# Moving the residual add and the second LayerNorm ahead of the expert accumulate in a staged attention, MLP and MoE kernel

## The chip, the core and the metric

One Trainium2 chip, of which one core is used. The kernel is written by hand in Bass: each engine has its own instruction stream, and the streams meet only at semaphores. The metric is the device time of one execution in microseconds (us). The kernel before took 1235.48 us (median of 3 runs, 1235.32 to 1239.31).

## The reference

Input is x of shape (4, 2048, 256), that is 8192 rows of 256. Two residual blocks follow each other.

```python
x = x + _L0_attn_ref(_layernorm(x), ...)
x = x + _L0_ffn_ref(_layernorm(x), ...)

# attention block: LayerNorm, q/k/v, elu+1 features, products per token over the heads
kv = einsum('bhnd,bhne->bnde', fk, v);  qkv = einsum('bhnd,bnde->bhne', fq, kv)
attn = qkv / (einsum('bhnd,bnd->bhn', fq, fk.sum(axis=1)) + 1e-06)
x = q_x + attn @ wo + bo
h = gelu(_ln(x, ln2_w, ln2_b) @ fc_w + fc_b)        # 256 -> 1024
return x + (h @ proj_w + proj_b)                     # 1024 -> 256

# second block: 2 of 8 experts for each batch entry, chosen from the mean over its 2048 rows
gates = softmax(top-2 of (x.mean(axis=1) @ gate_w.T + gate_b))
expert_out = gelu(einsum('bsd,eod->beso', x, expert_w) + expert_b)
return einsum('be,beso->bso', gates, expert_out)
```

## The kernel before

The 8192 rows are cut into 16 tiles of 512 rows. A tile passes through short stages with names of one or two letters. One program step handles one stage each of up to eight different tiles (a software pipeline); `LAG` says by how many steps a stage is behind the load of its tile. The lists `FULL` and `HEAD` give the order of the stages in a step, and every engine walks the same list, taking from each stage what it has to do there. `HEAD` is the step that also holds the gate of a batch entry (stage G). A wait's semaphore value is counted from the same lists (`INC`, `at`), so that moving a stage in a list moves all its waits.

The steps that have all the stages named below are 7 to 15 (`HEAD` in 7, 11 and 15, `FULL` in 8, 9, 10, 12, 13 and 14). Step 16 has them too, without the front of the pipeline. Step 17 has them without B0 and B9. Steps 2 to 6 have A2, R, B0, H and B9, but no expert stages yet. Steps 18 to 22 have only expert stages (of the ones below).

The stages at the end of a step, which the change touches, in the order of the list before:

- **A2** (tile i-2): TensorE multiplies the attention output with `w_o` into the two PSUM banks `ps`. VectorE adds them to `x1` (L741), takes the statistics (L622, L626, L745); GpSimd takes the power -0.5 of the variance (L458, `rs`).
- **F1** (tile i-7): TensorE multiplies `zT` with the first chosen expert into `pq` (L871); ScalarE takes gelu into `feat_v` (L579); VectorE scales it into `acc` (L813).
- **R** (tile i-2): VectorE normalizes `x1` into `hn` (L632). GpSimd then adds `x1` to its slot of `x_sb` (L464), which the MLP's end reads in the next step (JA, L757).
- **F3** (tile i-7): TensorE, second expert into `pq`; ScalarE, gelu into `xhT` (L579).
- **B0** (tile i-1): TensorE computes the first attention scores into `ps` (L926); VectorE masks them into `am` (L701).
- **F4** (tile i-7): VectorE adds the scaled second expert to `acc` (L819).
- **H** (tile i-2): TensorE transposes `hn` into `pt` (L859), ScalarE copies it to `hT` (L528), VectorE computes what the rounding left out (L724).
- **FX**: more experts than two, only when a gate ties; with these inputs it costs a load of a register and a branch.
- **B9** (tile i-1): more scores into `ps` (L926) and more masks (L701). TensorE waits here for the two masks of B0.
- **F2** (tile i-7): TensorE transposes `acc` into the banks `pj` (L1052), VectorE adds the residual (L836), and the result is stored. TensorE waits here for both `acc` of F4.

The next step begins, for TensorE, with **M1**: the first matmuls of the MLP of tile i-2 (L963), which read `hT`. TensorE works in program order, so a wait in F2 also holds M1.

On ScalarE the gelu of F1 waits until the `acc` of the tile before is complete; the gelu of F3 has the same wait with the value reduced by two (`-NC * e`), so that it doesn't wait for the two `acc` of F1 in its own step.

Of the kernel before, what the change touches and what calls it, by code (L numbers as in the profile page):

```python
# [8 lines left out]
H, HD = 16, 16  # L9
# [3 lines left out]
P = 128  # L13
NC = D // P
# [6 lines left out]
XRING = 4  # L21
# [24 lines left out]
LAG = {"L": 0, "DS": 0, "D1": 0, "X": 0, "D2": 0, "K0": 1, "K1": 1, "VL": 1, "VT": 1, "B0": 1, "B9": 1, "Y": 2, "N": 2, "A2": 2, "R": 2,  # L46
       "H": 2, "J7": 3, "JA": 3, "XS": 4, "J2": 4, "Z": 4, "E": 4, "F1": 7, "F3": 7, "F4": 7, "FX": 7, "XL": 7, "F2": 7}
FULL = ["L", "XS", "M1", "VL", "K0", "J2", "Y", "M2", "DS", "M3", "Z", "D1", "M4", "XL", "X", "J7", "JA", "E", "VT", "N", "D2", "K1", "A2",
        "F1", "R", "F3", "B0", "F4", "H", "FX", "B9", "F2"]
HEAD = ["L", "XS", "M1", "VL", "K0", "J2", "Y", "M2", "DS", "M3", "Z", "D1", "M4", "XL", "E", "X", "J7", "JA", "G", "VT", "N", "D2", "K1", "A2",  # L50
        "F1", "R", "F3", "B0", "F4", "H", "FX", "B9", "F2"]


def of_round(r):
# [4 lines left out]
def rounds(name):  # L59

    out = {}
    for r in range(ROUNDS):
        c, b = {
            "pq_full0": (1, 0), "pq_free0": (1, 0), "pq_full1": (1, 0), "pq_free1": (1, 0), "rest_ready": (2, 0),
            "pt_free0": (0, r % 2 == 0), "pt_free1": (0, r % 2 == 1), "am_used": (0, 1),
            "ps_full0": (0, 2 * (r < ROUNDS - 1)), "ps_free0": (0, 2 * (r < ROUNDS - 1)),
            "ps_full1": (0, 2 * (r < ROUNDS - 1)), "ps_free1": (0, 2 * (r < ROUNDS - 1)),
            "nd_out": (0, 16 * (r == ROUNDS - 1)), "num_in": (0, 48 * (r == ROUNDS - 1)),
        }[name]
        out.update({f"B{r + 1}": int(b), f"C{r + 1}": c, f"M{r + 1}": int(b) + c})  # L70
    return out
# [24 lines left out]
    "kq_in0": {"K0": 192}, "kq_in1": {"K1": 192}, "v_in": {"VL": 32 * NQ},  # L96
    "nd_out": rounds("nd_out"), "num_in": rounds("num_in"),
    "attnT_ready": {"N": 1},
    "y_ready": {"Y": 1}, "yb_ready": {"Y": 1}, "s_ready": {"P": 1, "R": 1},
    "h_ready": {"R": 1}, "rest_ready": rounds("rest_ready"), "h_round": {"H": NC},  # L100
    "z_ready": {"Z": 1},
    "pool_ready": {"G": 1}, "logit_ready": {"G": 1}, "gexp_ready": {"G": 1}, "gate_ready": {"G": 1},
# [11 lines left out]
class Place:  # L114
# [6 lines left out]
    def at(self, name, more=0):  # L121

        value = self.base.get(name, 0) + more
        for index, rate in self.rates:
            if rate.get(name, 0):
                value = index * rate[name] + value
        return value
# [62 lines left out]
def build(nc, x, wqkv, wo, fcw, pjw, gw, ew, eb, cols, rows, ident_d, mask_d, out):  # L190
# [7 lines left out]
    with ctx:  # L198
        def sb(name, shape, dt=f32):
            return ctx.enter_context(nc.sbuf_tensor(name, shape, dt))  # L200
# [23 lines left out]
        x_sb = sb("x_sb", [P, XRING, SUB, D])  # L224
# [80 lines left out]
        def waiter(eng, own=False):  # L305

            def wait(name, value):
                if not isinstance(value, int) or value > 0:
                    eng.wait_ge(S[name], value)
                    if own and not isinstance(value, int):  # L310
                        eng.sem_inc(held, 1)
            return wait
# [103 lines left out]
        @block.gpsimd  # L416
        def _(pool):
            wait = waiter(pool)
            nc.gpsimd.memset(mhalf[:, :], -0.5).then_inc(const_done, 1)
            nc.gpsimd.memset(vd[:, :], 0.0).then_inc(const_done, 1)  # L420

            nc.gpsimd.memset(vb[:, :, :], 1.0).then_inc(const_done, 1)
            nc.gpsimd.memset(held_act[:, :], 0.0).then_inc(const_done, 1)
            nc.gpsimd.memset(zero[:, :], 0.0).then_inc(const_done, 1)
            for j in range(NQ):
                nc.gpsimd.memset(den_eps[32 * j:32 * (j + 1)], DEN_EPS).then_inc(const_done, 1)
                pool.wait_ge(const_done, 6 + 2 * j)
                nc.gpsimd.memset(den_eps[32 * j:32 * j + HD], 0.0).then_inc(const_done, 1)
            pool.wait_ge(const_done, 5 + 2 * NQ)
            pool.wait_ge(w_in[3], 16)  # L430


            pool.sem_inc(S["s_ready"], 1)
            pool.sem_inc(S["acc_ready"], 1)
            pool.sem_inc(S["out_stored"], 16)
            for name in ("x_mm", "x_ge", "x_sum"):
                pool.sem_inc(S[name], 1)
            pool.sem_inc(S["xw_in"], 16)
            pool.sem_inc(S["chosen_in"], 16)

            def rows_of(lo):
                return row[:, lo:lo + D].unsqueeze(1).broadcast_to([P, SUB, D])

            def run(p):
                at = p.at
                if p.stage == "DS":
                    wait("var_ready", at("var_ready", 1))
                    nc.gpsimd.tensor_tensor(rs1[:, p.t % RING], var2[:, :, :],
                                            mhalf[:, :].rearrange("p (a s) -> p a s", a=2), ALU.pow).then_inc(S["rstd_ready"], 1)
                if p.stage == "Y":  # L450
                    wait("y_ready", at("y_ready", 1))
                    nc.gpsimd.tensor_tensor(x1[:, :, :], x1[:, :, :], rows_of(0), ALU.add).then_inc(S["yb_ready"], 1)

                    slot = x_sb[:, p.t % XRING]
                    nc.gpsimd.tensor_tensor(slot, slot, rows_of(D), ALU.add).then_inc(S["pool_chain"], 1)
                if p.stage == "A2":
                    wait("var_ready", at("var_ready", 1))
                    nc.gpsimd.tensor_tensor(rs[:, :], var2[:, 0], mhalf[:, 0:SUB], ALU.pow).then_inc(S["rstd_ready"], 1)  # L458
                if p.stage == "R":
                    slot = x_sb[:, p.t % XRING]  # L460
                    wait("h_ready", at("h_ready", 1))
                    wait("pool_chain", at("pool_chain"))
                    pool.sem_inc(held, 1)
                    nc.gpsimd.tensor_tensor(slot, slot, x1[:, :, :], ALU.add).then_inc(S["s_ready"], 1)  # L464
                if p.stage == "J2":
                    wait("varz_ready", at("varz_ready", 1))
                    nc.gpsimd.tensor_tensor(rsz[:, :], varz[:, :], mhalf[:, 0:SUB], ALU.pow).then_inc(S["rstdz_ready"], 1)

            walk(pool, run)


        @block.scalar
        def _(act):
            wait = waiter(act)
# [3 lines left out]
            def run(p):  # L478
                at = p.at
# [75 lines left out]
                if p.stage == "G":  # L555
# [7 lines left out]
                    for n in range(TOP):  # L563
                        e = act.value_load(choice_i[0:1, n:n + 1], min_val=0, max_val=E - 1)
                        act.dma_start(w_e[:, n], ew[:, e]).then_inc(S["chosen_in"], 16)
                        act.dma_start(b_e[:, n], eb[:, e]).then_inc(S["chosen_in"], 16)
                if p.stage in ("F1", "F3"):

                    if p.stage == "F3":
                        nc.scalar.activation(held_act[:, 1:2], held_act[:, 0:1], ACT.Gelu)  # L570

                    e = 0 if p.stage == "F1" else 1
                    if e == 0:
                        wait("v_out", at("v_out"))
                    wait("chosen_in", at("chosen_in"))
                    wait("acc_ready", at("acc_ready", -NC * e))
                    for m in range(NC):
                        wait(f"pq_full{m}", at(f"pq_full{m}", 1))
                        nc.scalar.activation((ge, ge3)[e][:, m], pq[m][:, :], ACT.Gelu,  # L579
                                             bias=b_e[:, e, m:m + 1]).then_inc(S[f"pq_free{m}"], 1)  # L580
                if p.stage == "FX":
# [9 lines left out]
                    with act.Else():  # L591
                        act.sem_inc(S["x_ge"], 2 * E)

            walk(act, run)


# [504 lines left out]
```

## Time and profile before

| | |
|---|---|
| median of 3 runs | 1235.48 us |
| the profiled execution | 1239.31 us, of which the span is 1237.5 us |
| TensorE (PE) busy | 1073.0 us, 87% of the span |
| VectorE (DVE) busy | 772.0 us, 62% |
| ScalarE (ACT) busy | 528.7 us, 43% |
| GpSimd (POOL) busy | 190.0 us, 15% |
| chain that ended last | PE 56%, DVE 16%, issue 9%, DMA 9%, ACT 7% |
| mean granted TensorE clock | 0.907 |

The profiled execution is the slowest of the three, 3.83 us (0.3%) over the median. The span is from the first to the last instruction; 1.8 us lie around it. A full step takes about 67 us.

In the rows below PE is TensorE, DVE is VectorE, ACT is ScalarE, POOL is GpSimd. L458 is line 458 of the kernel before.

### The profile page before, as it was taken

Reading aid. Unit: us, or ns where it says so; the run is one execution under the profiler, and the core shown is the slowest. Engines: PE = TensorE matmul, PEld = TensorE weight load, DVE = VectorE, ACT = ScalarE, POOL = GpSimd, SP = SyncE. Lnnn points to the kernel's source line nnn. Section 1 sums busy time; section 2 is a strip of 40 time slices with the busy share of each in tenths; the row PEclk is TensorE's granted clock in tenths of the full one; section 3 lists DMA queues with packets and bytes.
Section 4 is the critical chain, followed back from the end, with each engine's and each line's share of the span. In section 5 each row is a group of like instructions: output and inputs, shape, how many; then the busy total and the mean of one; then the engine's idle time right before and its main releaser. Section 6 shows DMA issues by size and latency. Waiting matters only on the chain.

```text
span 1237.5 us, 21621 instructions
## 1 busy us (share of the span) xinstructions
PE 1073.0 (87%) x7112; PEld 792.3 (64%) x7112; DVE 772.0 (62%) x1692; ACT 528.7 (43%) x835; POOL 190.0 (15%) x113
## 2 busy tenths in 40 slices
PE   6656897979797999999998999999999998796856
PEld 3344665758585858676775858676776767584623
DVE  1464656565666677676766586766767674656333
ACT  2413343545445453636354444636354454232322
POOL 1010202112121212030301212120302012121000
PEclk9758797979797999999898989999899999898969
DMA  4893928475655767584747566674838585311023
GB/s 166 173 185 98 174 87 175 119 161 124 140 139 138 152 149 167 153 174 126 182 120 179 119 153 140 162 166 140 179 109 184 145 181 134 86 52 60 17 75 113
DMA packets 242509, 170.06 MB, mean 137 GB/s; under 512 B 177040, under 2 KB 218256, under 8 KB 240144
## 3 DMA queue, kind: packets, MB, share of 16 engines
q1 hardware_dynamic: 235792, 158.80, 55.1%
q10 hardware_dynamic: 6656, 10.50, 2.4%
q8 instruction: 32, 0.52, 0.2%
q14 instruction: 29, 0.24, 0.1%
HBM read 93.75 MB, written 75.50 MB: 137 GB/s over the span
## 4 chain that ended last, share of the span: by engine, by line
PE 56%; DVE 16%; issue 9%; DMA 9%; ACT 7%; SPq 1%; POOL 1%; DVEq 1%; ACTq 0%; POOLq 0%
PE pq L963 13%; PE pj L949 10%; PE ps L926 9%; PE pq L871 7%; PE pt L935 5%; DMA nd<-scratch_nd 4%; DMA scratch_nd<-ot 4%; DVE nd L728 3%; DVE am L701 3%; PE pq L908 2%; DVE acc L819 2%; PE ps L1006 2%; PE ps L908 2%; PE pj L1052 2%; PE pt L908 1%
## 5 line engine op out<-in xcount | busy, mean ns | idle before, releaser
L717 DVE TENSOR_TENSOR hidden<-xhT,hidden 128x512 fp32r<-128x512 f32 x128 | 104.0, 812 | 215.2 <-ACT hidden L542 215.1
L541 ACT ACTIVATE xhT<-pq,col 128x512 f32<-128x512 f32 x128 | 88.0, 688 | 333.2 <-PE pq L963 332.9
L963 PE MATMUL pq<-hT,w_fc 128*128 128x512 f32 x768 | 220.3, 426 | 4.9 <-issue 3.1
L949 PE MATMUL pj<-w_pj,hidden 128*128 128x256 f32 x1536 | 213.4, 288 | 2.7 <-DVE hidden L717 2.7
L949 PEld LDWEIGHTS pj<-w_pj,hidden 128*128 128x128 f32 x1536 | 190.8, 188 | 17.3 <-DVE hidden L717 3.7
L926 PE MATMUL ps<-kq 48*128 48x128 f32 x1024 | 155.2, 434 | 35.1 <-DVE am L701 18.5
L926 PEld LDWEIGHTS ps<-kq 48*128 48x128 f32 x1024 | 133.8, 329 | 76.2 <-issue 47.6
L701 DVE TENSOR_TENSOR am<-ps,mask 128x512 f32<-128x512 f32 x256 | 163.9, 681 | 22.3 <-PE ps L926 21.5
L963 PEld LDWEIGHTS pq<-hT,w_fc 128*128 128x128 f32 x768 | 146.6, 204 | 35.2 <-issue 4.8
L871 PE MATMUL pq<-zT,w_e 128*128 (+1 forms) x256 | 116.8, 605 | 9.6 <-DMA b_e<-in_eb 7.3
L458 POOL TENSOR_TENSOR rs<-var,mhalf 128x4 f32<-128x4 f32 x16 | 18.5, 1159 | 559.3 <-DVE var L745 559.3
L548 ACT ACTIVATE ot<-pt,den_eps 128x512 f32<-128x512 f32 x64 | 78.4, 1225 | 33.4 <-PE pt L935 33.3
L871 PEld LDWEIGHTS pq<-zT,w_e 128*128 128x128 f32 x256 | 47.6, 193 | 67.3 <-issue 53.3
L935 PE MATMUL pt<-am,vb 128*32 128x128 f32 x2048 | 78.6, 301 | 10.0 <-DVE am L701 9.7
L542 ACT ACTIVATE hidden<-pq,col 128x512 fp32r<-128x512 f32 x128 | 87.0, 680 | 0.0
L728 DVE RECIPROCAL nd<-nd 128x512 f32<-128x512 f32 x16 | 53.6, 3352 | 50.9 <-DMA nd<-scratch_nd 50.9
L935 PEld LDWEIGHTS pt<-am,vb 128*32 128x32 f32 x2048 | 59.5, 120 | 36.8 <-issue 29.4
L1006 PE MATMUL ps<-w_o,hT 128*128 128x256 f32 x384 | 58.6, 314 | 26.3 <-DVE hT L731 21.1
L1006 PEld LDWEIGHTS ps<-w_o,hT 128*128 128x128 f32 x384 | 52.8, 210 | 34.1 <-DVE hT L731 22.4
L908 PE MATMUL pq<-xhT,w_qkv 128*128 128x512 f32 x128 | 64.8, 654 | 2.5 <-ACT xhT L485 1.8
L908 PE MATMUL pt<-xhT,w_qkv 128*128 128x512 f32 x128 | 57.5, 592 | 0.0
L908 PE MATMUL ps<-xhT,w_qkv 128*128 128x512 f32 x128 | 57.5, 592 | 0.0
(114 smaller groups left out, 1263.9 us busy)
## 6 DMA issues: line engine op xcount, KB each, us to landing
kq<-scratch_q SPq DMA_DIRECT2D x192, 128.0 KB, 3.6
kq<-scratch_k SPq DMA_DIRECT2D x192, 128.0 KB, 4.6
scratch_q<-hidden SPq DMA_DIRECT2D x32, 512.0 KB, 4.6
scratch_k<-hidden SPq DMA_DIRECT2D x32, 512.0 KB, 6.1
scratch_nd<-ot SPq DMA_DIRECT2D x16, 1024.0 KB, 3.9
nd<-scratch_nd SPq DMA_DIRECT2D x48, 256.0 KB, 3.4
x_sb<-in_x SPq DMA_DIRECT2D x16, 512.0 KB, 4.7
scratch_v<-feat_v ACTq DMA_DIRECT2D x16, 512.0 KB, 2.8
```

What stands on the lines that cost most here:

```text
L541: nc.scalar.activation(gelub[:, u], pq[u][:, :], ACT.Gelu, bias=b_fc[:, m:m + 1])
L542: nc.scalar.activation(hidden[:, m % SLOTS, 0], pq[u][:, :], ACT.Gelu, bias=b_fc[:, m:m + 1]).then_inc(S[f"pq_free{u}"], 1)
L701: nc.vector.tensor_tensor(am[:, 2 * b + h].rearrange("p (g n) -> p g n", n=P), ps[b][:, :].rearrange("p (g n) -> p g n", n=P), mask[:, :]. ...
L717: nc.vector.tensor_tensor(hidden[:, m % SLOTS, 1], gelub[:, u], hidden[:, m % SLOTS, 0].bitcast(f32), ALU.subtract).then_inc(S["rest_ready ...
L728: link(nc.vector.reciprocal(den, den))
L871: last = nc.tensor.matmul(pq[m][:, :], w[:, c, P * m:P * (m + 1)], zT[:, p.t % RING, c], start=(c == 0), stop=(c == NC - 1))
L908: last = nc.tensor.matmul(bank[:, :], w_qkv[:, j // NC, c, P * (j % NC):P * (j % NC + 1)], xhT[:, c], start=(c == 0), stop=(c == NC - 1))
L926: last = nc.tensor.matmul(ps[j // 2][:, P * g:P * (g + 1)], group(kd, j, g), group(qd, j, g), start=True, stop=True)
L935: last = nc.tensor.matmul(pt[r % 2][32 * j:32 * j + 32, P * g:P * (g + 1)], vb[:, GG * j + RG * r + g], am[:, j, P * g:P * (g + 1)], start ...
L949: last = nc.tensor.matmul(pj[u][:, D * s:D * (s + 1)], hidden[:, m % SLOTS, a, lo:lo + P], w_pj[:, b, m], start=(m == 0 and n == 0 and s = ...
L963: last = nc.tensor.matmul(pq[m % 2][:, :], w_fc[:, b, c, P * m:P * (m + 1)], hT[:, a, c], start=(n == 0), stop=(n == len(order) - 1))
L1006: last = nc.tensor.matmul(ps[u][:, D * s:D * (s + 1)], attnT[:, a, c, lo:lo + P], w_o[:, b, c], start=(c == 0 and n == 0), stop=(c == NC - ...
```

## The change

In both lists stage R now stands ahead of F1, and H ahead of F4. On GpSimd the add of L464 moves from R into A2: it stands right behind the power, and waits for the two adds of L741 (`ps_free0`, `ps_free1`) instead of for `hn` (`h_ready`). On ScalarE the gelu of F3 now waits for the full count of `acc_ready`, which holds the two `acc` of F1 of the same step.

```diff
 FULL = [..., "D2", "K1", "A2",
-        "F1", "R", "F3", "B0", "F4", "H", "FX", "B9", "F2"]
+        "R", "F1", "F3", "B0", "H", "F4", "FX", "B9", "F2"]
 HEAD = [..., "D2", "K1", "A2",
-        "F1", "R", "F3", "B0", "F4", "H", "FX", "B9", "F2"]
+        "R", "F1", "F3", "B0", "H", "F4", "FX", "B9", "F2"]
...
-    "y_ready": {"Y": 1}, "yb_ready": {"Y": 1}, "s_ready": {"P": 1, "R": 1},
+    "y_ready": {"Y": 1}, "yb_ready": {"Y": 1}, "s_ready": {"P": 1, "A2": 1},
...
                 if p.stage == "A2":
+                    slot = x_sb[:, p.t % XRING]
                     wait("var_ready", at("var_ready", 1))
                     nc.gpsimd.tensor_tensor(rs[:, :], var2[:, 0], mhalf[:, 0:SUB], ALU.pow).then_inc(S["rstd_ready"], 1)
-                if p.stage == "R":
-                    slot = x_sb[:, p.t % XRING]
-                    wait("h_ready", at("h_ready", 1))
+                    for b in range(2):
+                        wait(f"ps_free{b}", at(f"ps_free{b}", 1))
                     wait("pool_chain", at("pool_chain"))
                     pool.sem_inc(held, 1)
                     nc.gpsimd.tensor_tensor(slot, slot, x1[:, :, :], ALU.add).then_inc(S["s_ready"], 1)
...
-                    wait("acc_ready", at("acc_ready", -NC * e))
+                    wait("acc_ready", at("acc_ready"))
```

The instructions of TensorE and of SyncE stand in the same order as before. VectorE, from the statistics of A2 to FX, in step 16 (the loop steps have the same order with register instructions between):

```order
 L745 TENSOR_SCALAR var<-mv 128x4 [waits dve_chain]
+L632 TENSOR_SCALAR hn<-x,mv,rs 128x256 [waits lo_ready,rstd_ready]
+L632 TENSOR_SCALAR hn<-x,mv,rs 128x256 x3
 L813 TENSOR_SCALAR acc<-feat_v,gtop 128x512 [waits pq_free0,gate_ready]
 L813 TENSOR_SCALAR acc<-feat_v,gtop 128x512 [waits pq_free1]
-L632 TENSOR_SCALAR hn<-x,mv,rs 128x256 [waits lo_ready,rstd_ready]
-L632 TENSOR_SCALAR hn<-x,mv,rs 128x256 x3
 L701 TENSOR_TENSOR am<-ps,mask 128x512 [waits ps_full0,f_ready]
 L701 TENSOR_TENSOR am<-ps,mask 128x512 [waits ps_full1]
+L724 TENSOR_TENSOR hT<-pt,hT 128x512 [waits h_round] x2
 L819 SCALAR_TENSOR_TENSOR acc<-xhT,gtop,acc 128x512 [waits acc_ready,pq_free0]
 L819 SCALAR_TENSOR_TENSOR acc<-xhT,gtop,acc 128x512 [waits acc_ready,pq_free1]
-L724 TENSOR_TENSOR hT<-pt,hT 128x512 [waits h_round] x2
```

The four `hn` moved ahead of the two `acc` of F1, so that these now stand between `hn` and the masks of B0; the two `hT` moved ahead of the two `acc` of F4.

GpSimd in a `FULL` step (A2 and R; the power is L458 before and L459 after):

```order
 L448 TENSOR_TENSOR rs<-var,mhalf 128x8
 L309 ISA
-L458 TENSOR_TENSOR rs<-var,mhalf 128x4 [waits var_ready]
-L464 TENSOR_TENSOR x_sb<-x_sb,x 128x1024 [waits h_ready,pool_chain]
+L459 TENSOR_TENSOR rs<-var,mhalf 128x4 [waits var_ready]
+L309 ISA
+L464 TENSOR_TENSOR x_sb<-x_sb,x 128x1024 [waits pool_chain,ps_free0,ps_free1]
```

The two instructions stay neighbours; what the second waits for has changed from `hn` to the adds of L741.

## Rows read from the trace of the kernel before

**Rows 1.** The page: busy time of each engine, share of the span, instructions.
```profile
PE 1073.0 (87%) x7112; PEld 792.3 (64%) x7112; DVE 772.0 (62%) x1692; ACT 528.7 (43%) x835; POOL 190.0 (15%) x113
```

**Rows 2.** Waits: engine and line, waited for, us in total, times, longest.
```profile
DVE hn L632 <- POOL rs L458: 10.1, 14, 1.1
...
PE pj L1052 <- DVE acc L819: 18.3, 16, 1.8
```

**Rows 3.** Timeline, end of step 8 (FULL): start, length in us, engine, line, [idle before].
```profile
523.73 0.88 DVE L813 TENSOR_SCALAR acc<-feat_v,gtop 128x512 f32<-128x512 f32 x2
...
523.83 1.25 POOL L458 TENSOR_TENSOR rs<-var,mhalf 128x4 f32<-128x4 f32 x1 [33.80 <-DVE var L745]
525.12 1.38 DVE L632 TENSOR_SCALAR hn<-x,mv,rs 128x256 f32<-128x256 f32 x4 [0.50 <-POOL rs L458]
525.35 1.21 PE L926 MATMUL ps<-kq 48*128 48x128 f32 x8
525.45 0.69 ACT L579 ACTIVATE xhT<-pq,b_e 128x512 f32<-128x512 f32 x1 [1.03 <-PE pq L871]
526.59 1.29 DVE L701 TENSOR_TENSOR am<-ps,mask 128x512 f32<-128x512 f32 x2
...
526.72 2.39 POOL L464 TENSOR_TENSOR x_sb<-x_sb,x 128x1024 f32 x1 [1.64 <-DVE hn L632]
527.35 1.08 ACT L528 ACTIVATE hT<-pt 128x512 fp32r<-128x512 f32 x2 [1.21 <-PE pt L859]
527.80 2.65 DVE L819 SCALAR_TENSOR_TENSOR acc<-xhT,gtop,acc 128x512 f32<-128x512 f32 x2
...
528.18 1.21 PE L926 MATMUL ps<-kq 48*128 48x128 f32 x8 [0.42 <-DVE am L701]
530.37 1.28 DVE L724 TENSOR_TENSOR hT<-pt,hT 128x512 fp32r<-128x512 f32 x2
530.61 1.97 PE L1052 MATMUL pj<-ident,acc 128*128 128x128 f32 x8 [1.23 <-DVE acc L819]
...
532.23 2.47 PE L963 MATMUL pq<-hT,w_fc 128*128 128x512 f32 x6
```

**Rows 4.** Line 458, all 16: duration min/median/max in ns, first and last start.
```profile
L458 POOL TENSOR_TENSOR rs<-var,mhalf x16: 1006/1197/1259, 127.4 to 1131.4; 128x4 f32<-128x4 f32 x16
```

**Rows 5.** Timeline: GpSimd beside other VectorE work in step 9, and F4 of step 14.
```profile
543.69 1.11 POOL L467 TENSOR_TENSOR rsz<-varz,mhalf 128x4 f32<-128x4 f32 x1 [14.58 <-DVE varz L764]
...
544.03 1.38 DVE L632 TENSOR_SCALAR x<-x_sb,mv,rs 128x256 f32 x4 [0.42 <-issue]
...
937.95 1.84 DVE L819 SCALAR_TENSOR_TENSOR acc<-xhT,gtop,acc 128x512 f32<-128x512 f32 x1
```

**Rows 6.** Timeline, end of step 7 (HEAD).
```profile
461.14 2.38 POOL L464 TENSOR_TENSOR x_sb<-x_sb,x 128x1024 f32<-128x1024 f32 x1 [1.62 <-DVE hn L632]
...
463.55 1.53 DVE L819 SCALAR_TENSOR_TENSOR acc<-xhT,gtop,acc 128x512 f32<-128x512 f32 x2
...
465.21 1.09 PE L1052 MATMUL pj<-ident,acc 128*128 128x128 f32 x8 [0.22 <-DVE acc L819]
...
466.34 1.66 PE L963 MATMUL pq<-hT,w_fc 128*128 128x512 f32 x6
```

**Rows 7.** Stretches of steps 7 and 8: busy by engine, granted PE clock, DMA share, GB/s.
```profile
458.00:468.00 10.00, 9.30 (x50) 6.08 (x52) 8.02 (x18) 3.02 (x6) 3.59 (x2) 1.00 0.68 155
523.00:533.00 10.00, 8.24 (x40) 6.02 (x39) 9.29 (x22) 2.46 (x4) 3.64 (x2) 0.88 0.71 156
```

**Rows 8.** Timeline: F2 in steps 16 and 17, and two rows of step 21.
```profile
1074.64 1.09 PE L1052 MATMUL pj<-ident,acc 128*128 128x128 f32 x8 [0.21 <-DVE acc L819]
...
1137.97 1.09 PE L1052 MATMUL pj<-ident,acc 128*128 128x128 f32 x8 [1.84 <-DVE acc L819]
...
1217.90 0.49 DVE L813 TENSOR_SCALAR acc<-feat_v,gtop 128x512 f32<-128x512 f32 x1 [1.23 <-ACT feat_v L579]
...
1218.90 0.69 ACT L579 ACTIVATE xhT<-pq,b_e 128x512 f32<-128x512 f32 x1 [0.94 <-PE pq L871]
```

## The prediction

> **What bounds the kernel now.** I read the page first: TensorE is busy for 87% of the span, more than any other engine [rows 1]. So what counts is where TensorE waits, and the view of the waits comes next. At the end of every expert tile it waits in F2 for the `acc` of F4, 16 times, 18.3 us in all, and VectorE waits for GpSimd's power ahead of `hn`, 14 times, 10.1 us in all [rows 2]. The third view is the timeline of one step's end [rows 3]. There the reader is to see who holds whom. TensorE does the scores of B0 until 526.56, and waits 0.42 us for the masks before the scores of B9. It then waits 1.23 us for `acc` before F2, and M1 follows without a gap. M1 also needs `hT`, which ends at 531.65 and is not late (M1 starts at 532.23). So in a full step the last thing that holds TensorE is `acc`, not `hT`.
>
> The same rows show one loss that the change aims away: the first `acc` of F4 meets GpSimd's add (526.72 to 529.11). The pair takes 2.65 us there, and 1.53 us in step 7, where the add is over before it starts [rows 3, 6]. The first one alone still took 1.84 us in step 14 [rows 5]; it is so in the six FULL steps.
>
> **The change part by part.** I work out step 8 [rows 3] and put every instruction at its new place.
>
> *The power and `hn`.* The power took 1.25 us beside the `acc` of F1, and the shortest of all 16 took 1.006 us [rows 3, 4]. With F1 behind it, I take 1.01: it ends at 524.84 and not 525.08. `hn` starts at 524.87 and ends at 526.25, 0.25 us earlier. TensorE doesn't profit: its B0 ends at 526.56 anyway, and only then come the transposes of H.
>
> *GpSimd's add* has no wait left and starts behind the power, at about 524.9, for 2.38 us, to 527.27. Does it hold the four `hn`, which run at the same time? No row shows an L632 beside a long add. The nearest: the same instruction form beside the power of L467 took its usual 1.38 us for four [rows 5], but that power reads only four numbers for each partition. Four of them take 1.38 us, 0.35 us for 256 elements each; two masks, which read one stream from PSUM and go beside the add unhindered, take 1.29 us, 0.65 us for 512. The pace is the same, so `hn` looks like an instruction that reads one stream. Bounds: 0 and the whole overlap, 2.4 us. I take 0.
>
> *The `acc` of F1* would start at 526.17, while the add runs. Two take 0.88 us, 0.44 us for 512 elements [rows 3], against the masks' 0.65: less time than one element at a time would need at the masks' pace, and the power beside it took 0.24 us longer. I take it that it is held by the add as the `acc` of F4 is. That one ended 0.55 us after the add: 527.80, plus half of 1.53, plus the pair's lengthening of 1.12, is near 529.68, and the add ended at 529.11. An `acc` of F1, which goes nearly twice as fast, ends about 0.3 us after it: 527.56, the second 527.97. Bounds: end at 527.05 (not held), or 527.97.
>
> The Trainium skill ("SBUF — State Buffer", section "Who interferes with whom") has a rule for this: a VectorE instruction with two SBUF inputs, or one in a mode that uses both ports, excludes a reading GpSimd instruction for the whole of its length and whoever starts first has the ports, while one with a single SBUF input outside those modes is not touched. The trace agrees for F4 (1.84 us in step 14 against 0.77 in step 7) [rows 5, 6]. By that rule the add's new place trades one stall for another.
>
> *B0's masks* then run 527.90 to 529.18 (before 526.59 to 527.88), and the scores of B9, 0.30 us behind them, 529.48 to 530.69. TensorE idles 1.3 us more there, but this is inside the next wait.
>
> *ScalarE's gelu of F3*, at 523.74 and 525.45 before, now waits for both `acc` of F1, until 528.15. Two at a pitch of 0.58 end at 529.43; queued behind them on ScalarE are the two copies of H, 529.35 to 530.43 (before 527.35 to 528.43), and VectorE's `hT` waits for these: 529.98 to 531.27. Only then comes F4: two `acc` without the add beside them, 1.53 us [rows 6], 531.2 to 532.7. F2 starts 0.16 us behind them, at 532.87. Before it started at 530.61. **FULL step: +2.26 us**, six times, 13.6 us.
>
> *HEAD steps*, by step 7 [rows 6]. The power ends at 459.32, the add runs from 459.35 to 461.73, the `acc` of F1 end at 462.4; the masks start at 462.35 anyway and hardly move. The gelus of F3 run 462.6 to 463.9, the copies to 464.85, `hT` to 465.7, `acc` to 467.15, F2 starts at 467.3 instead of 465.21: **+2.1 us**, three times, 6.3 us. In these F4 didn't meet the add before, so nothing is won back.
>
> *Steps 16 and 17* [rows 8]. In 16 TensorE was slow ahead of the masks, and F3 and the copies keep their times; what stays is `acc` behind `hT`, 1.28 us less the 0.2 that M1 had waited for `hT`: +1.1. In 17 the wait in F2 was already 1.84 us; F1, gelu, copies, `hT` and `acc` follow one another there too, and I take the FULL step's value: about +2.3.
>
> *At nothing.* In steps 2 to 6 there are no expert stages, and VectorE's work at that place is masks and `hT`, the kinds that the add doesn't slow (the masks beside it in step 8 took their usual 1.29 us). In steps 18 to 22 the new wait of ScalarE is met: the second `acc` of F1 ends at 1218.39, the gelu of F3 starts at 1218.90 for want of its matmuls [rows 8], 0.5 us of cover. SyncE's order is the same; its loads and stores move with F2.
>
> *Nothing absorbs the shift*: TensorE is busy for nearly all of M1 to M4, and the later DMAs hang on its results. Sum of the waits: 13.6 + 6.3 + 1.1 + 2.3 = **23.3 us**.
>
> *The clock.* In step 7 the two waits were 0.45 and 0.22 us, the granted clock 1.00, F2 took 1.09 and M1's first six 1.66 us. In step 8, with 0.42 and 1.23 us of waiting, the clock was 0.88 on the mean (part of it at 1.2 GHz), and the same work took 1.97 and 2.47 us: 1.69 us lost [rows 3, 6, 7]. With about 4 us of waiting in every one of the 11 steps, the FULL ones lose that already, perhaps longer; the others will begin to. Bounds for a step: 0 and 1.7 us more; I take half, 0.85, times 11 = **9.4 us**.
>
> **The sum**: +32.7 us on the profiled execution's 1239.3 gives 1272.0. That execution is 3.8 us above the median shown, and the same difference on the median gives 1235.5 + 32.7 = **1268 us**, 2.6% slower.
>
> **Rivals.**
>
> *A: the `acc` of F1 is not held by the add.* Then its pair ends at 527.05, the gelus at 528.5, copies 529.5, `hT` 530.35, `acc` 531.8, F2 532.0: +1.35 us in a FULL step, some 1.25 in a HEAD step, 1.1 and 1.4 in steps 16 and 17: 8.1 + 3.8 + 2.5 = 14.4, and with a few us of clock about 1252. For it: no row has this `acc` beside a long add. Against: its pace, and the lengthened power. 17%.
>
> *B: the add holds `hn` too.* `hn` ends near 528.6, F1 529.45, gelus and copies 531.8, `hT` 532.65, `acc` 534.1, F2 534.3: +3.7 us a step, 11 times, is 39 us, with the clock about 1286. For it: the add starts when `hn` does. Against: its one-stream pace. 11%.
>
> *C, the other side: F4's stall goes and nothing takes its place.* F4's pair falls from 2.65 to 1.53 us in six steps (-6.7 us) and `hn` comes 0.25 us earlier in eleven (-2.7): 1226 us. It decides if F4 still ends by 529.3, that is if `hT` (1.28 us), which now stands ahead of it, had been covered by a wait of VectorE. Against it: between the masks and F4 VectorE has no idle time in step 8 (the masks end at 527.88, `acc` starts at 527.80), and ScalarE's copies end at 528.43 even before the change. 6%.
>
> *D: the longer waits are absorbed* by later waits of TensorE for DMA results that don't move: within 0.3%, 1235. Against it: those DMAs start from TensorE's own results. 6%.
>
> **How the numbers follow.** Forecast 60%, around 1260 to 1277 by the clock term and the stall. A 17%, B 11%, C 6%, D 6%. A measurement of this kernel tells 0.3% (3.7 us) from no change. Slower by more: 60 + 17 + 11 = 88%; within: 6%; faster: 6%. The range reaches down to A with little clock cost, 1247, and up to just short of B, 1284.
>
> **What would show it.** Right: in the FULL steps `acc` of F1 lengthened to near 1.5 us or more beside L464; F3's gelus after it; `hT` ahead of F4; TensorE's wait for L819 in F2 near 2 us and over 30 us in all, its wait for the masks near 2 us in FULL steps; F4 at 0.75 us each everywhere; the clock below 0.907 on the mean. Wrong: four `hn` longer than 1.38 us (B), `acc` of F1 at 0.88 for two (A), or F2's wait no longer than now (C, D).

## The result, and the profile after

The changed kernel takes 1290.5 us (median of 4 runs, 1288.2 to 1294.8), against 1235.4 us before: 1.0445 times the time (95% interval 1.0408 to 1.0481), 55 us more. The forecast was 1268 us: the direction was right, the size too small, and 1290 lies above the range. The profiled execution took 1284.6 us, with a span of 1282.8 us. It is 45.3 us longer than the profiled one before, and the traces can explain only these. The profiled execution before was the slowest of its kernel and the one after was faster than the four runs of the median; its mean granted clock was 0.896, theirs 0.889 to 0.892, so a part of the other 10 us goes with the clock.

TensorE's work is the same, its waits are not. The page of the profile of the changed kernel, first row:

```profile
PE 1075.2 (84%) x7112; PEld 795.2 (62%) x7112; DVE 798.2 (62%) x1692; ACT 526.7 (41%) x835; POOL 186.4 (15%) x113
```

Its groups of instructions (behind the first bar: busy us, mean ns of one; behind the second: idle time before, and what ended it), for `hn`:

```profile
L632 DVE TENSOR_SCALAR hn<-x,mv,rs 128x256 f32<-128x256 f32 x64 | 54.4, 908 | 18.0 <-POOL rs L459 18.0
```

Its waits, columns as in [rows 2]:

```profile
ACT xhT L579 <- DVE acc L813: 63.8, 11, 6.9
...
PE pt L859 <- DVE hn L632: 40.1, 14, 5.4
PE pj L1052 <- DVE acc L819: 35.0, 16, 4.4
```

In the kernel before, the group of `hn` and its wait read:

```profile
L632 DVE TENSOR_SCALAR hn<-x,mv,rs 128x256 f32<-128x256 f32 x64 | 22.1, 408 | 10.1 <-POOL rs L458 10.1
```

```profile
PE pt L859 <- DVE hn L632: 17.0, 5, 3.4
```

and [rows 2] for L1052, 18.3 us. TensorE is busy 2.2 us longer in all (1075.2 against 1073.0 [rows 1]). It waits 23.1 us more for `hn` ahead of H, and 16.7 us more for `acc` ahead of F2: 39.8 us together, where all its idle time grew by 43.1 us (45.3 less 2.2). The 64 instructions of `hn` take 32.3 us more, 2.02 us in each of the 16 tiles. That is what the forecast had put at nothing.

The end of step 8 in the changed kernel, whose rows answer to [rows 3]:

```profile
531.66 0.17 DVE L745 TENSOR_SCALAR var<-mv 128x4 f32<-128x4 f32 x1
531.91 1.01 POOL L459 TENSOR_TENSOR rs<-var,mhalf 128x4 f32<-128x4 f32 x1 [33.70 <-DVE var L745]
532.88 2.35 POOL L464 TENSOR_TENSOR x_sb<-x_sb,x 128x1024 f32 x1
532.95 3.40 DVE L632 TENSOR_SCALAR hn<-x,mv,rs 128x256 f32<-128x256 f32 x4 [1.12 <-POOL rs L459]
...
536.28 0.87 DVE L813 TENSOR_SCALAR acc<-feat_v,gtop 128x512 f32<-128x512 f32 x2
536.52 1.24 PE L859 MATMUL pt<-ident,hn 128*128 128x128 f32 x8 [1.88 <-DVE hn L632]
537.07 1.27 DVE L701 TENSOR_TENSOR am<-ps,mask 128x512 f32<-128x512 f32 x2
537.30 1.27 ACT L579 ACTIVATE xhT<-pq,b_e 128x512 f32<-128x512 f32 x2 [6.84 <-DVE acc L813]
538.45 1.09 ACT L528 ACTIVATE hT<-pt 128x512 fp32r<-128x512 f32 x2
538.49 1.23 PE L926 MATMUL ps<-kq 48*128 48x128 f32 x8 [0.74 <-DVE am L701]
539.08 1.29 DVE L724 TENSOR_TENSOR hT<-pt,hT 128x512 fp32r<-128x512 f32 x2 [0.74 <-ACT hT L528]
540.29 1.53 DVE L819 SCALAR_TENSOR_TENSOR acc<-xhT,gtop,acc 128x512 f32<-128x512 f32 x2
...
541.98 1.97 PE L1052 MATMUL pj<-ident,acc 128*128 128x128 f32 x8 [2.26 <-DVE acc L819]
...
543.60 2.91 PE L963 MATMUL pq<-hT,w_fc 128*128 128x512 f32 x6
```

Read it with the power as the start. The long add begins 0.97 us behind the power's start, `hn` 0.07 us later, and `hn` takes 3.40 us instead of 1.38. The add ends at 535.23, and the four end 1.1 us after it: the longest of the 64 `hn` took 2.45 us where before none took over 0.42, so the first of the four was held until the add was over. The rest follows in order: TensorE waits 1.88 us for H, where it had not waited, then 0.74 us for the masks (0.42 before) and 2.26 us for F4 (1.23 before). F4 itself is free of the add, 1.53 us for two instead of 2.65. From the start of the power to the start of F2 step 8 took 6.78 us before (523.83 to 530.61 [rows 3]) and takes 10.07 now, 3.29 us more; the forecast had 2.26.

With the same two marks in every step the 45.3 us divide up. In steps 7 to 17 this stretch is longer by 3.0 to 3.4 us (in step 16 by 2.0), 34.4 us in all; what lies between the stretches and after the last one is longer by 7.4 us; steps 2 to 6 lose 7.0 us from power to power, and the changed kernel had been 3.6 us ahead at the power of step 2.

### The profile page after: what moved, and what is told of

Its sections match the earlier page's. It is cut to its first block, busy times and chain, and to the rows that moved or that the text cites. A ratio compares the mean times of both kernels' runs of the same rounds, so it can differ in the third digit from the quotient of the medians.

```text
span 1282.8 us, 21648 instructions
## 1 busy us (share of the span) xinstructions
PE 1075.2 (84%) x7112; PEld 795.2 (62%) x7112; DVE 798.2 (62%) x1692; ACT 526.7 (41%) x835; POOL 186.4 (15%) x113
## 4 chain that ended last, share of the span: by engine, by line
issue 57%; PE 22%; DVE 10%; POOL 6%; ACT 3%; DMA 1%; DVEq 1%; ACTq 1%; POOLq 0%; SPq 0%
PE pq L963 7%; PE ps L926 3%; PE pj L949 3%; POOL rs L448 2%; PE pq L871 2%; PE pt L935 2%; DVE am L701 2%; PE pj L1052 2%; DVE acc L819 1%; DVE stat L622 1%; DVE hn L632 1%; POOL rs L459 1%; ACT hidden L542 1%; POOL x L452 1%; PE pt L859 1%
## 5 line engine op out<-in xcount | busy, mean ns | idle before, releaser
L717 DVE TENSOR_TENSOR hidden<-xhT,hidden 128x512 fp32r<-128x512 f32 x128 | 104.3, 815 | 227.2 <-ACT hidden L542 227.0
L963 PE MATMUL pq<-hT,w_fc 128*128 128x512 f32 x768 | 223.3, 430 | 5.6 <-issue 4.3
L701 DVE TENSOR_TENSOR am<-ps,mask 128x512 f32<-128x512 f32 x256 | 164.1, 682 | 18.3 <-PE ps L926 14.6
L963 PEld LDWEIGHTS pq<-hT,w_fc 128*128 128x128 f32 x768 | 148.9, 207 | 35.9 <-issue 5.2
L459 POOL TENSOR_TENSOR rs<-var,mhalf 128x4 f32<-128x4 f32 x16 | 16.2, 1010 | 559.4 <-DVE var L745 559.4
L935 PEld LDWEIGHTS pt<-am,vb 128*32 128x32 f32 x2048 | 58.7, 119 | 36.5 <-issue 30.2
L1006 PE MATMUL ps<-w_o,hT 128*128 128x256 f32 x384 | 58.2, 312 | 26.9 <-DVE hT L731 21.7
L632 DVE TENSOR_SCALAR hn<-x,mv,rs 128x256 f32<-128x256 f32 x64 | 54.4, 908 | 18.0 <-POOL rs L459 18.0
L467 POOL TENSOR_TENSOR rsz<-varz,mhalf 128x4 f32<-128x4 f32 x16 | 17.8, 1111 | 322.6 <-DVE varz L764 322.6
```

Source lines behind the costliest of these rows:

```text
L632: last = nc.vector.tensor_scalar(dst[:, s], src[:, s], mean(s), rstd(s), ALU.subtract, ALU.mult)
L701: nc.vector.tensor_tensor(am[:, 2 * b + h].rearrange("p (g n) -> p g n", n=P), ps[b][:, :].rearrange("p (g n) -> p g n", n=P), mask[:, :]. ...
L717: nc.vector.tensor_tensor(hidden[:, m % SLOTS, 1], gelub[:, u], hidden[:, m % SLOTS, 0].bitcast(f32), ALU.subtract).then_inc(S["rest_ready ...
L935: last = nc.tensor.matmul(pt[r % 2][32 * j:32 * j + 32, P * g:P * (g + 1)], vb[:, GG * j + RG * r + g], am[:, j, P * g:P * (g + 1)], start ...
L963: last = nc.tensor.matmul(pq[m % 2][:, :], w_fc[:, b, c, P * m:P * (m + 1)], hT[:, a, c], start=(n == 0), stop=(n == len(order) - 1))
L1006: last = nc.tensor.matmul(ps[u][:, D * s:D * (s + 1)], attnT[:, a, c, lo:lo + P], w_o[:, b, c], start=(c == 0 and n == 0), stop=(c == NC - ...
```

## The experiments

All ratios are to the kernel before, run again beside each group of experiments. Each edit is against the kernel that the heading names. The cuts of code are shortened: "..." and "the add" (the instruction of L464) stand for lines left out, and the entry of `s_ready` in `INC` moves with the add.

### Which VectorE instructions does GpSimd's add hold?

```
trials, each started by pow(128x4): form x 3 in a row | behind the pow nothing ("alone"), an add(128x1024, 2 SBUF inputs) or a memset(128x1024)
tensor_scalar(dst, src, col[:,0:1], col[:,1:2], subtract, mult)   256, 512, 1024 elements (the form of hn)
tensor_scalar(dst, src, col[:,0:1], None, mult)                   512 (the form of F1's acc)
tensor_scalar(dst, src, 0.5, 1.5, subtract, mult)                 256
bn_stats 256; tensor_tensor with two SBUF inputs 512; with PSUM and SBUF 512; tensor_scalar from PSUM 256
```

> A kernel of its own that computes nothing of the reference: it runs nine forms of VectorE instructions, three of each in a row, once alone and once started by GpSimd's power with a GpSimd add of 128x1024 (two SBUF inputs) right behind the power, as in the changed kernel; two forms also beside a GpSimd memset. Theory 1 (the pace of the four hn hid it: tensor_scalar with two pointer scalars moves two elements at a time and pays a fixed cost for its scalars): per instruction in a row 256 elements take about 0.33 us, 512 about 0.46, 1024 about 0.73, and beside the add the first is held until about 0.17 us after the add (2.4 us), at all three sizes. Theory 2 (one stream; the pointer scalars alone are read where GpSimd reads): 256 elements 0.33, 512 0.60, 1024 1.13 us; held beside the add only with pointer scalars, not with constants. Either way: one pointer and 512 elements is held; two SBUF inputs held; bn_stats, PSUM with one SBUF input and PSUM with pointers not held under theory 1, the last one held under theory 2. Beside the memset: nothing held if only reads collide; the 256-element form held if writes collide too.

It ran once, and each trial stands in it once. Its timeline, each form alone and then beside the add (L39, L42 and L45 are the form of `hn` with 256, 512 and 1024 elements, L48 that of F1's `acc`, L51 has constants, L54 is bn_stats, L57 has two SBUF inputs, L63 reads PSUM; the last two rows are beside the memset):

```profile
6.54 1.06 DVE L39 TENSOR_SCALAR dst<-src,col 128x256 f32<-128x256 f32 x3 [1.27 <-POOL pr L89]
...
8.74 2.34 POOL L91 TENSOR_TENSOR pa<-pa,pb 128x1024 f32<-128x1024 f32 x1
8.81 3.07 DVE L39 TENSOR_SCALAR dst<-src,col 128x256 f32<-128x256 f32 x3 [1.21 <-POOL pr L89]
...
13.10 1.46 DVE L42 TENSOR_SCALAR dst<-src,col 128x512 f32<-128x512 f32 x3 [1.22 <-POOL pr L89]
...
15.76 3.47 DVE L42 TENSOR_SCALAR dst<-src,col 128x512 f32<-128x512 f32 x3 [1.21 <-POOL pr L89]
...
20.45 2.26 DVE L45 TENSOR_SCALAR dst<-src,col 128x1024 f32<-128x1024 f32 x3 [1.22 <-POOL pr L89]
...
23.91 4.26 DVE L45 TENSOR_SCALAR dst<-src,col 128x1024 f32<-128x1024 f32 x3 [1.21 <-POOL pr L89]
...
29.39 1.28 DVE L48 TENSOR_SCALAR dst<-src,col 128x512 f32<-128x512 f32 x3 [1.22 <-POOL pr L89]
...
31.88 3.35 DVE L48 TENSOR_SCALAR dst<-src,col 128x512 f32<-128x512 f32 x3 [1.21 <-POOL pr L89]
...
36.44 0.70 DVE L51 TENSOR_SCALAR dst<-src 128x256 f32<-128x256 f32 x3 [1.22 <-POOL pr L89]
...
38.35 2.83 DVE L51 TENSOR_SCALAR dst<-src 128x256 f32<-128x256 f32 x3 [1.21 <-POOL pr L89]
...
44.68 1.08 DVE L54 BATCH_NORM_STATS2 stat<-src 128x6 f32<-128x256 f32 x3 [1.21 <-POOL pr L89]
...
48.15 1.90 DVE L57 TENSOR_TENSOR dst<-src,other 128x512 f32<-128x512 f32 x3 [2.39 <-POOL pr L89]
...
51.25 4.02 DVE L57 TENSOR_TENSOR dst<-src,other 128x512 f32<-128x512 f32 x3 [1.21 <-POOL pr L89]
...
65.71 1.45 DVE L63 TENSOR_SCALAR dst<-bank,col 128x256 f32<-128x256 f32 x3 [1.21 <-POOL pr L89]
...
69.18 1.65 DVE L39 TENSOR_SCALAR dst<-src,col 128x256 f32<-128x256 f32 x3 [2.02 <-POOL pr L89]
...
72.04 1.90 DVE L57 TENSOR_TENSOR dst<-src,other 128x512 f32<-128x512 f32 x3 [1.21 <-POOL pr L89]
```

Theory 1 holds. Three instructions of the form of `hn` take 1.06, 1.46 and 2.26 us with 256, 512 and 1024 elements: 0.40 us for 3 x 256 more, 0.80 for 3 x 512 more, so 0.52 ns for an element. One of 1024 elements takes 0.75 us, where theory 1 (two elements at a time) had 0.73 and theory 2 (one stream) 1.13. The rest of the 256-element instruction is a fixed cost; without the pointer scalars three take 0.70 us, so the two pointers cost 0.12 us in each instruction. One size alone had hidden this. Beside the add every `tensor_scalar` from SBUF is held: the form of `hn` by 2.01, 2.01 and 2.00 us at the three sizes, that of F1's `acc` by 2.07, the one with constants by 2.13. The pair of SBUF inputs is held too (4.02 against 1.90 alone), but neither bn_stats (1.08 both ways) nor the forms that read PSUM (the one shown 1.45 both ways). The pointers are not what collides, and neither is a tensor that both read: in the kernel `hn` and the add both read `x1`, in the trial they have no tensor in common. A memset, which only writes, still holds the form of `hn` (1.65 against 1.06 us).

### The changed kernel with the add out of the way

```diff
-    order: ... "R", "F1", "F3", "B0", "H", "F4", "FX", ...      (add behind the power, in A2)
+    order: ... "R", "F1", "F3", "B0", "H", "F4", "S", "FX", ... (add in a stage S of its own)
+                if p.stage == "S":
+                    wait("h_ready", at("h_ready")); wait("acc_ready", at("acc_ready"))
```

> The changed kernel with GpSimd's long add taken out of the way: it waits for the acc of F4 and runs beside the copies and masks after it. Theory (the add beside hn is the larger part of the loss beyond the forecast): hn takes 1.38 us for four again, FULL steps lose 1.35 us, HEAD steps 1.25, as worked out for rival A, steps 2 to 6 nothing: 1250 us (1243 to 1258). Rival (the new order of F1, F4 and the new wait of the gelu are the loss, the add only fills time that is waited anyway): 1275 us or more.

Measured: 1253.4 us, 1.0164 (1.0133 to 1.0194), within the theory's range: 2.8% of the 4.45% is the place of the add, 1.6% the rest of the change. TensorE's wait for `hn` is back to 17.0 us, that for `acc` is 30.9.

### The kernel before with only the add moved to its new place

```diff
                     nc.gpsimd.tensor_tensor(rs[:, :], ..., ALU.pow)      (stage A2)
-                if p.stage == "R":
-                    wait("h_ready", at("h_ready", 1))
+                    wait ps_free0, ps_free1
                     wait("pool_chain", ...); the add
```

> The kernel before with only GpSimd's add moved behind the power; lists and the gelu's wait as before. Theory: hn takes 3.4 us for four, H and the masks come 2 us later, F4 is no longer held, so F2 starts only 0.6 to 0.8 us later in steps 7 to 17, and steps 2 to 6 lose 1.5 us each: 1250 to 1256 us with the clock. Rival (the hold of hn adds in full, 2 us in each of 16 steps): 1268 us. Rival (the add's place is harmless without the new order): 1232 to 1238.

Measured: 1253.7 us, 1.0178 (1.0124 to 1.0232), with the old lists and the old gelu wait, as the theory had it. Step 8 there:

```profile
532.83 0.88 DVE L813 TENSOR_SCALAR acc<-feat_v,gtop 128x512 f32<-128x512 f32 x2
...
534.15 2.36 POOL L464 TENSOR_TENSOR x_sb<-x_sb,x 128x1024 f32 x1
534.21 3.42 DVE L632 TENSOR_SCALAR hn<-x,mv,rs 128x256 f32<-128x256 f32 x4 [0.50 <-POOL rs L459]
...
537.79 1.09 PE L859 MATMUL pt<-ident,hn 128*128 128x128 f32 x8 [2.15 <-DVE hn L632]
```

The same hold, without any new order. Against the kernel before it costs 1.8%, because F4, which the add no longer meets, gives 1.1 us back in the FULL steps; F2 comes without a wait in this step, and its waits fall from 18.3 to 9.2 us in all. Against the next experiment, where the add meets neither, the same place costs 2.7%, which is the 2.8% that it costs in the changed kernel.

### The kernel before with the add behind F4

```diff
-        "F1", "R", "F3", "B0", "F4", "H", ...
+        "F1", "R", "F3", "B0", "F4", "S", "H", ...
-                    wait("h_ready", at("h_ready", 1))
+                    wait("h_ready", at("h_ready")); wait("acc_ready", at("acc_ready"))
```

> The kernel before with only GpSimd's add moved behind the acc of F4, where it meets no instruction of VectorE that it can hold. Theory: the pair of F4 falls from 2.65 to 1.53 us in the six FULL steps, F2 starts 1.1 us earlier: 6.7 us, and with a shorter stretch at 1.2 GHz up to 5 more: 1226 to 1230 us. Rival (TensorE only waits elsewhere, for hT or the masks): 1234 to 1237.

Measured: 1221.1 us, 0.9907 (0.987 to 0.9943): faster than both kernels, and by more than expected. Step 8, same columns (the stage adds a line, so L820 is `acc` of F4, L1053 F2, L964 M1, L465 the add):

```profile
522.61 1.53 DVE L820 SCALAR_TENSOR_TENSOR acc<-xhT,gtop,acc 128x512 f32<-128x512 f32 x2
...
524.30 1.09 PE L1053 MATMUL pj<-ident,acc 128*128 128x128 f32 x8
524.36 2.39 POOL L465 TENSOR_TENSOR x_sb<-x_sb,x 128x1024 f32 x1 [4.47 <-DVE acc L820]
...
525.39 1.67 PE L964 MATMUL pq<-hT,w_fc 128*128 128x512 f32 x6
```

F2 has no wait left here, and it takes 1.09 us and M1's first six 1.67 us, where they took 1.97 and 2.47 us before [rows 3]. The granted clock is 1.00 over 516 to 530 us, where step 8 had 0.88 before [rows 7], and with the 1.2 us of waiting 1.7 us of slower work went. In all, the wait of F2 falls from 18.3 to 9.9 us, and TensorE is busy 1062.5 us with the same matmuls, against 1073.0: in this pair of profiled executions the second, 10.5 us, is the larger part, and the expectation had at most 5 us for it.

### R alone, H alone, both, and the gelu's wait

The first three have the add behind F4 in common, so that the order is priced without collisions.

```diff
 r_first_add_late
-        "F1", "R", "F3", "B0", "F4", "S", "H", ...
+        "R", "F1", "F3", "B0", "F4", "S", "H", ...
 h_first_add_late
+        "F1", "R", "F3", "B0", "H", "F4", "S", ...
```

> R ahead of F1 as in the changed kernel, everything else as in the run that moved only the add behind F4 (1221 us there). Worked out for step 8: hn starts 0.25 us earlier, F1's two acc stand between it and the masks, the masks end 0.4 us later, F4 and F2 start 0.4 us later in the six FULL steps; in HEAD steps the masks wait for their scores anyway. Theory (the move of R costs little once the add is away): 0 to 4 us above 1221. Rival (R's move is a main part of the loss): 10 us or more above.

Measured: 1227.1 us, 0.9935 (0.9912 to 0.9958), 0.3% above the 0.9907 without, as the theory had it; the intervals overlap. R's move costs little, if anything.

> H ahead of F4 as in the changed kernel, everything else as in the run that moved only the add behind F4 (1221 us). Worked out for step 8: hT waits for the second copy of H (528.43), ends at 529.1, F4 at 530.6, F2 starts 1.3 us later than at 529.5, in 11 steps: 14 us, and some 3 to 6 by the clock. Theory: 1236 to 1242. Rival (F4 is not what F2 waits for once it is not held): within 4 us of 1221.

Measured: 1248.9 us, 1.0104 (1.0057 to 1.0152). H ahead of F4 costs 2.0%, some 24 us, the larger part of what the new order costs. TensorE's wait for `acc`:

```profile
PE pj L1053 <- DVE acc L820: 26.1, 16, 3.2
```

against 9.9 us with the add behind F4 alone: 16.2 us, 1.5 us in each of 11 steps, where I had 1.3. But the time lies above the 1236 to 1242 us expected, and the wait is only half of it. Between the two profiled executions lie 30.2 us: the 16.2 us of waiting, and 16.6 us more in which TensorE is busy with the same matmuls (1079.1 against 1062.5; L963's, L964 there, 225.1 against 214.4); other waits are 2.6 us shorter. The mean granted clock is 0.902 against 0.919. The expectation had 3 to 6 us for the clock.

```diff
 both_first_add_late: the changed kernel, add behind F4, and
-                    wait("acc_ready", at("acc_ready"))
+                    wait("acc_ready", at("acc_ready", -NC * e))
```

> The changed kernel with the add behind F4 and with ScalarE's old wait for the gelu of F3 (it doesn't wait for F1's acc). With the added wait this was 1253 us. Theory: the wait delays the copies of H by about 0.9 us in the FULL steps and 0.8 in HEAD steps, 8 to 10 us with the clock: 1243 to 1246 us here. Rival (the added wait is covered, as the gelus of F3 have time): 1251 to 1255.

Measured: 1252.0 us, 1.0134 (1.0092 to 1.0175). With the added wait it was 1.0164 (1.0133 to 1.0194). The difference of 0.3% is smaller than the theory's 8 to 10 us, the time is the rival's, and the intervals overlap. The traces show the wait of F2 at 25.9 against 30.9 us: the added wait does reach TensorE, with 5 us.

> The changed kernel (1290 us) with only ScalarE's old wait for the gelu of F3. There hn is held by the add, the gelus wait until F1's acc at 537.15 in step 8 and the copies of H come at 538.45 instead of 537.1. Theory: hT, F4 and F2 come 1.0 to 1.3 us earlier in 11 steps, with the clock 12 to 16 us: 1274 to 1279. Rival (VectorE's own order sets F4, the copies are early enough): 1287 to 1291.

Measured: 1278.5 us, 1.0376 (1.0332 to 1.0421), against 1.0445 with the wait. The time lies in the theory's range, but by the ratios the wait is worth 0.7%, some 8 us, where the theory had 12 to 16; these intervals overlap too, if barely. In the changed kernel the wait seems to cost more, because F1's `acc` stands behind a held `hn`. F2's wait is 25.9 us there and 35.0 us with it.

### The add back in R, with the changed lists

```diff
 against the changed kernel
-                    wait ps_free0, ps_free1; the add           (stage A2)
+                if p.stage == "R":
+                    wait("h_ready", at("h_ready", 1)); the add
```

> The changed kernel with GpSimd's add put back into R, where it waits for hn as before; the lists and the gelu's wait are the changed ones. The add then becomes ready while the first acc of F1 runs. Theory (who finds the ports free has them): hn takes 1.38 us again; the add starts about 0.2 us behind hn's end, lets the first acc finish and then holds the second one, masks and gelus come 1 to 2 us later than without: 1262 to 1270 us. Rival (the second acc follows so closely that the add gets in only behind it, beside the masks): 1250 to 1256, as with the add behind F4.

Measured: 1253.8 us, 1.0163 (1.0135 to 1.0191). The rival holds; the theory had the wrong loser. Step 8:

```profile
519.72 1.38 DVE L632 TENSOR_SCALAR hn<-x,mv,rs 128x256 f32<-128x256 f32 x4 [1.12 <-POOL rs L458]
521.02 0.88 DVE L813 TENSOR_SCALAR acc<-feat_v,gtop 128x512 f32<-128x512 f32 x2
521.32 2.81 POOL L464 TENSOR_TENSOR x_sb<-x_sb,x 128x1024 f32 x1 [1.64 <-DVE hn L632]
521.81 1.29 DVE L701 TENSOR_TENSOR am<-ps,mask 128x512 f32<-128x512 f32 x2
```

`acc` of F1 takes its usual 0.88 us for two, and the add takes 2.81 instead of 2.35 us: read by these times, VectorE's second `acc` follows the first, and the add gets in only behind both (its end at 524.13 less 2.35 is 521.78, the second `acc` ends at 521.90). It then stands beside masks, `hT` waits for copies, and F4 comes later. F2's wait is 30.9 us in all, as with the add behind F4. So one condition, the add waiting for `hn` or not, is worth 1.0445 against 1.0163, and the add's place behind `hn` is as good as the one behind F4 once H is ahead of F4.

### A better version

The kernel before with the add behind F4 was run again, and beside it one that also moves GpSimd's other long add there (L455, the row of biases on the same slot, which in stage Y holds an L717):

```diff
 (stage Y)
-                    nc.gpsimd.tensor_tensor(slot, slot, rows_of(D), ALU.add).then_inc(S["pool_chain"], 1)
 (stage S, behind acc of F4)
+                    nc.gpsimd.tensor_tensor(slot, slot, rows_of(D), ALU.add).then_inc(S["pool_chain"], 1)
+                    wait("pool_chain", at("pool_chain", 1))
```

> The kernel before with only the add moved behind F4, a second time, for comparison with the next one on the same chip: 0.9907 of the kernel before was measured (0.987 to 0.9943); the same again.

> As add_late_again, and GpSimd's other long add on the same slot (L455, the row of biases, which in stage Y held one instruction of L717 by 1.1 to 1.3 us in nearly every step) is moved behind F4 too, ahead of the first: both run beside the masks of B9 and the first matmuls of the MLP. Theory: L717 falls to 0.69 us everywhere, the masks behind it come earlier, and TensorE's waits for them at L935 (8.9 us in 12 waits) mostly go: 4 to 8 us below add_late. Rival (those waits are not on the path that sets the end): the same as add_late within 2 us.

Measured: 1222.7 us, 0.9913 (0.9892 to 0.9934), and 1219.6 us, 0.9882 (0.9862 to 0.9902). The second is 3.2 us below the first by the medians, less than 4 to 8 and more than the rival's 2, and the intervals overlap: whether moving L455 gains anything is open. Its hold is gone (L717, L716 there, is busy 92.2 us in all against 103.5). TensorE's wait for the masks at this place, in the second one:

```profile
PE pt L934 <- DVE am L700: 5.7, 4, 1.4
```

In the first one it was 9.1 us in 12 waits: eight short ones went, with 3.4 us, and the four long ones stayed. But the waits for masks ahead of the scores (L925 there) grew from 18.7 us to 21.7, which gives most of it back. By the medians it is the fastest kernel of this case.

## Why the prediction was right or wrong

**What bounds the kernel**: right. `acc` of F4 is what TensorE waits for at the end of a full step; taking the add off it alone gave 0.9907.

**The power and `hn`'s start**: right, 1.01 us.

**The hold of `hn`**: this is the step that failed. The bounds named, 0 and 2.4 us, held the 2.02 us measured, but I took 0, from a pace at one size: 0.35 us for 256 elements, against 0.65 for a mask's 512, read as one stream. The form trials show a fixed cost and 0.52 ns an element. The rows had a second size: `acc` of F1, a `tensor_scalar` from SBUF too (with one pointer), took 0.44 us for 512 elements, 0.09 us more than `hn` for half as many, and that one I called held for its pace. A second row of the trace that I used, L632 beside the power of L467 [rows 5], was no test, since that power reads four numbers. Rival B described what came, with 1286 us and 11%. It had 3.7 us in each of 11 steps (which is 40.7 us, not the 39 that it says) and nothing for steps 2 to 6; measured are 34.4 us in the eleven and 7.0 in the others. So its time came near by two errors against each other.

**The `acc` of F1**: the form is held as taken (3.35 against 1.28 us for three), but it never met the add, since `hn`, held first, came before it. In step 8 it took 0.87 us. So the term that I had for it was not paid, and the larger one ahead of it was.

**Masks, gelus, copies, `hT`, F4**: the chain runs in the order laid out. The gelus start behind F1's `acc` (at 537.30, the second ending at 537.15), the copies follow at 538.45, `hT` and F4 after them; F2's wait is 2.26 us (2.2 in the working) and the masks' wait 0.74 us where I had 1.7; H's wait of 1.88 us has taken its place and more. The wait of F3's gelu was in the sum; alone it is worth 0.3% without the held `hn` and 0.7% with it, neither clear of the noise. A detail of the rows: the add met F4 in step 17 too (the second `acc` at 1136.02 took 1.90 us), so that the stall that the change removes was there in seven steps, not six.

**Steps 2 to 6 at nothing**: wrong by the same step. They have `hn` and the add too. In step 5, before and after:

```profile
325.35 1.38 DVE L632 TENSOR_SCALAR hn<-x,mv,rs 128x256 f32<-128x256 f32 x4 [1.12 <-POOL rs L458]
...
326.87 1.97 PE L859 MATMUL pt<-ident,hn 128*128 128x128 f32 x8 [3.42 <-DVE hn L632]
```

```profile
325.48 2.34 POOL L464 TENSOR_TENSOR x_sb<-x_sb,x 128x1024 f32 x1
325.55 3.39 DVE L632 TENSOR_SCALAR hn<-x,mv,rs 128x256 f32<-128x256 f32 x4 [1.12 <-POOL rs L459]
...
329.07 1.96 PE L859 MATMUL pt<-ident,hn 128*128 128x128 f32 x8 [5.43 <-DVE hn L632]
```

TensorE waits 5.43 us there instead of 3.42: in this step the 2.0 us come through in full. Over the five steps 7.0 us are lost, counted from power to power.

**Steps 18 to 22 at nothing**: right. ScalarE waited for L813 11 times in all, the last time in step 17 (the gelus at 1177.57); from step 18 on its gelus wait for their matmuls.

**The clock**: the mean granted clock fell from 0.907 to 0.896. In step 8 F2 took 1.97 us as before, M1's first six 2.91 instead of 2.47. In all the profiled pair shows only 2.2 us more of TensorE's busy time, less than the 9.4 taken, although the waits grew by 40 us. In other pairs it is much more: 10.5 us less with the add behind F4, 16.6 us more when H then moves ahead of F4. So the term is real, but its size doesn't follow the length of the waits, and what sets it is open.

**The sum by parts, as the runs have it**: H ahead of F4 about 2.0% more, R ahead of F1 and the gelu's wait about 0.3% each (neither clear of the noise), and the add beside `hn` instead of out of the way 2.8%. The old place of the add, beside F4, had itself cost 0.9%; the change did remove that, as rival C says, and paid 2.8% for it with the new place.

The Trainium skill ("SBUF — State Buffer", section "Who interferes with whom") counts `tensor_scalar` from SBUF among the forms that can take both ports. The form trials agree: all five trials of it beside the add took 2.00 to 2.13 us longer. The prediction had the rule's other half, one SBUF input outside those modes goes free, and put `hn` under it; bn_stats and the form from PSUM are what belongs there.

## What to carry to other kernels

When an instruction is moved off one collision, list every instruction that will run beside it at the new place and look for a collision there; the one nearest to the critical path decides, and a wait that looks superfluous (the add on `hn`) may be what keeps two instructions apart. Of the places tried here, the best for GpSimd's long add was behind the `acc` that TensorE waits for, beside VectorE work that reads PSUM. Don't judge how an instruction reads from its time at one size: two sizes separate the fixed cost from the pace.

## What the runs showed of the hardware that was not expected

- A `tensor_scalar` on fp32 in SBUF with two pointer scalars goes at 0.52 ns an element, with a fixed cost that is 0.12 us larger than with constants: three of 256 elements take 1.06 and 0.70 us.
- GpSimd's add with 128x1024 elements holds such an instruction that starts 0.07 us behind it until the add is over: four take 3.40 instead of 1.38 us. Where VectorE's instruction runs already and a second one follows, the add takes 2.81 instead of 2.35 us and the two take their usual 0.88.
- A memset of GpSimd, 0.95 us, holds the form of `hn` (1.65 against 1.06 us for three), though it reads nothing. Three instructions with two SBUF inputs beside the same memset took 1.90 us, as alone.
